# Where the pad rows of a mixture-of-experts block list are sent: between two stages, or inside the block loop

**Trace summary.** How to read it: one execution, slowest core, us unless ns; L and a number is a source line. 1 busy time by engine, 2 the same in 40 slices (tenths; PEclk the granted TensorE clock), 3 DMA queues, 4 the chain that set the end, 5 groups by cost and what they waited for, 6 DMA issues and landing times.

```text
span 586.9 us, 13694 instructions
## 1 busy us (share of the span) xinstructions
PE 532.1 (91%) x3811; PEld 398.4 (68%) x3811; DVE 407.9 (70%) x1192; ACT 340.6 (58%) x865; POOL 380.5 (65%) x471
## 2 busy tenths in 40 slices
PE   8778999999999999999999979726999999998892
PEld 7645677667667777766766656415888888886681
DVE  2856778898788898999989976442555555554472
ACT  2204868768668777876876767621555555531154
POOL 6634675788788888888888643551555555665253
PEclk9967999999999999999999999967999999999897
DMA  8643343564554455455444451116555555552993
GB/s 283 182 137 85 93 129 106 161 195 121 169 150 124 136 153 154 116 145 139 118 115 129 136 199 37 52 62 184 169 174 169 175 165 156 171 164 82 366 352 141
DMA packets 97864, 89.44 MB, mean 152 GB/s; under 512 B 8608, under 2 KB 88224, under 8 KB 97408
## 3 DMA queue, kind: packets, MB, share of 16 engines
q1 hardware_dynamic: 88464, 67.65, 39.1%
q0 software_dynamic: 6864, 18.82, 10.0%
q10 hardware_dynamic: 2464, 2.11, 1.3%
HBM read 40.11 MB, written 27.10 MB: 115 GB/s over the span
## 4 chain that ended last, share of the span: by engine, by line
PE 61%; DVE 11%; POOL 10%; issue 8%; DMA 6%; SPq 2%; ACT 1%; POOLq 0%; ACTq 0%; DVEq 0%
PE ps_score L1213 12%; PE ps_unit L1076 7%; PE ps_score L1049 6%; PE ps_max L1061 6%; PE ps_unit L1227 6%; DVE negmax L746 5%; PE ps_unit L1081 5%; PE ps_score L1205 3%; POOL xs_dram L436 3%; PE ps_score L1097 3%; PE ps_unit L1097 3%; DVE rope_a L761 2%; DMA stacks<-mT 2%; PE ps_score L1114 2%; PE ps_score L1240 2%
## 5 line engine op out<-in xcount | busy, mean ns | idle before, releaser
L746 DVE TENSOR_REDUCE negmax<-ps_max 128x2 f32<-128x512 f32 x256 | 171.9, 684 | 24.2 <-PE ps_max L1061 23.8
L548 ACT ACTIVATE probs<-ps_score 128x512 f32<-128x512 f32 x256 | 148.3, 597 | 43.7 <-PE ps_score L1049 43.0
L522 POOL DMA_INDIRECT ys_dram<-planes,answer_i x79 | 75.8, 959 | 64.6 <-issue 44.5
L1061 PE MATMUL ps_max<-stacks 96*128 96x256 bf16 x512 | 100.6, 279 | 8.9 <-DMA stacks<-planes 4.5
L1049 PE MATMUL ps_score<-stacks 98*128 98x256 bf16 x512 | 99.4, 277 | 4.8 <-DMA stacks<-mT 4.8
L1213 PE MATMUL ps_score<-wgu,V 128*128 x316 | 81.4, 380 | 0.0
L1049 PEld LDWEIGHTS ps_score<-stacks 98*128 98x128 bf16 x512 | 44.3, 98 | 48.0 <-issue 19.1
L436 POOL DMA_INDIRECT xs_dram<-x,slot_i x64 | 63.7, 996 | 16.6 <-issue 16.1
L1061 PEld LDWEIGHTS ps_max<-stacks 96*128 96x128 bf16 x512 | 49.2, 99 | 22.3 <-DVE negmax L746 9.6
L1076 PE MATMUL ps_unit<-xT_b,wqk 128*128 128x256 f32 x240 | 61.8, 404 | 1.1 <-DMA bqk_sb<-in_bqk 1.1
L978 DVE COPY V<-ps_max 128x128 f32<-128x128 f32 x79 | 23.1, 292 | 52.0 <-PE ps_max L1221 52.0
(11 more groups left out here) (183 smaller groups left out, 1013.9 us busy)
## 6 DMA issues: line engine op xcount, KB each, us to landing
stacks<-planes SPq DMA_DIRECT2D x372, 64.0 KB
probs<-xs_dram SPq DMA_DIRECT2D x79, 129.0 KB, 2.2
xT_b<-in_xT SPq DMA_DIRECT2D x16, 256.0 KB, 3.7
wgu<-in_gup SPq DMA_DIRECT2D x8, 512.0 KB, 6.1
xn<-in_x SPq DMA_DIRECT2D x16, 256.0 KB, 3.7
stacks<-ys_dram SPq DMA_DIRECT2D x3, 1024.0 KB, 11.6
wgu<-ys_dram SPq DMA_DIRECT2D x3, 1024.0 KB, 13.4
out<-x SPq DMA_DIRECT2D x6, 512.0 KB, 4.5
```

Source lines behind the costliest of these rows:

```text
L522: pool.indirect_dma_start(out=ys_dram, out_offset=bass.IndirectOffsetOnAxis(ap=answer_i[:, u4:u4 + 1], axis=0), in_=yb[:, u4, :], in_offse ...
L548: nc.scalar.activation(probs[:, pair % 4, 2 * (head % 2):2 * (head % 2) + 2], score_bank(b, head).rearrange("p (k t) -> p k t", k=ST), ACT ...
L746: V_.tensor_reduce(negmax[:, :, h // 8, h % 8], ps_max[:, h % 2], X, ALU.max, negate=True).then_inc(s_red, 1)
L1061: mm = T.matmul(ps_max[:, head % 2, qt, :], stacks[0:QROWS, b % 3, 0, head, qt * P:(qt + 1) * P], stacks[0:QROWS, b % 3, 1, head, :], star ...
```

**Timings so far.**

- runs, us: 579.57, 589.05, 588.95
- median, us: 588.95
- profiled execution, us: 588.76
- its span, us: 586.9
- granted TensorE clock, mean: 0.956
- PE busy: 532.1 us (91%)
- DVE busy: 407.9 us (70%)
- ACT busy: 340.6 us (58%)
- POOL busy: 380.5 us (65%)

**Task.**

```python
x = L0_attn_x                                   # (16, 256, 256)
x = _layernorm(x + _L0_attn_ref(x, ...))        # q, k, v, rope, softmax, out_w
# _L0_ffn_ref(x): E = 16, I = 128, TOPK = 2
logits = x @ gate_w.T
p = sigmoid(logits); p = p / sum(p)
w, idx = top_k(p, TOPK); w = w / sum(w)
gate, up = split(einsum('th,ehf->etf', x, gate_up_proj))
y = einsum('eti,eih->eth', silu(gate) * up, down_proj)
x = _layernorm(x + sum over the two chosen experts of w * y)
```

**Modification.** The eight pads that ScalarE sent before the block loop and the four that SyncE sent before it are moved. SyncE now sends all sixteen, one behind every second load, behind loads 8, 10, ... 38. Before, it sent four of them behind loads 8, 16, 24 and 32.

```diff
-            late_pads = list(range(8, E, 2))
+            late_pads = list(range(E))
             sp.wait_ge(s_pad, 1)
-            for e in range(0, 8, 2):
-                pad(e)
             sp.wait_ge(s_be, 1)
             sp.wait_ge(s_scat, 16 * TOPK * TILES)
             for b in range(NBLK):
                 load(b)
-                if b >= 8 and b % 8 == 0 and late_pads:
+                if b >= 8 and b % 2 == 0 and late_pads:
                     pad(late_pads.pop(0))
...
             act.wait_ge(s_warm, 1)
-
-            act.wait_ge(s_pad, 1)
-            for e in range(1, E, 2):
-                at = act.value_load(pad_i[0:1, e:e + 1], min_val=0, max_val=E * CAP)
-                act.dma_start(xs_dram[bass.ds(at, P), :], pads[e * P:(e + 1) * P, :]).then_inc(s_padded, 16)
```

**Predicted.** It took the last scatter and SyncE's first load to bound the path between attention and experts, and TensorE the block loop. 588.95 - 0.9, with nothing added in or after the loop, gave about 588.0 us, range 579.0 to 590.0.

**After the run.** The kernel now needs 0.91% more time.

| | before | after |
|---|---|---|
| median, us (20 runs each) | 588.56 | 592.80 |
| lowest and highest, us | 579.57, 596.28 | 586.19, 595.80 |
| profiled execution, us | 588.76 | 590.94 |
| its span, us | 586.9 | 589.1 |
| PE busy, us | 532.1 | 534.1 |

The ratio after to before is 1.0091, 95% interval 1.0064 to 1.0118: slower by nearly one per cent, within the 2% band but outside the range given, which ended at 590.0. The medians in this document are of all runs, while a ratio compares only the fast runs of a kernel with the fast runs of the kernel before taken beside it, so the two can differ: here the medians are 4.24 us apart, and the ratio stands for 5.4 us.

What follows compares the result with a forecast made beforehand.

Steps and rivals of the forecast that it cites:

- SyncE's cost: In the block loop, a pad costs SyncE 0.57 us and a load 0.34; 1.25 us per two blocks against TensorE's 3.25.
- Loads run up to eight blocks ahead.: In the block loop, SyncE's loads were taken to run up to eight blocks ahead; no time of its own.
- nothing waits for the last pad: Late in the block loop, last pad behind load 38, load 49 first to wait for pads: eleven blocks between.
- The gain between attention and experts: Between attention and experts, removing the pads' contention for the DMA engines shortens the path by about 0.9 us.
- The scatter itself: Between attention and experts, the last scatter of token rows, undisturbed by pads, lands about 0.6 us sooner.
- The first load: Between attention and experts, SyncE's first load after the last scatter lands perhaps 0.3 us sooner.
- None of the pads' traffic is on the path: In the block loop, twelve more pads, 4.3 us in all, fit into the DMA engines' free time, adding nothing.
- The way to a slower end: In the block loop, added pads delay loads or answer stores; TensorE waits for all 4.3 us, giving about 592 us.
- behind it: After the block loop, nothing changes.

**Why the prediction was wrong.**

**Main cause.** The change made SyncE the slowest engine of the block loop, and the loop 6.28 us longer (139.24 us from TensorE's first block to the start of the last scatter of answers, against 132.96). A pad takes SyncE 1.33 us and a load 1.14, mostly to read the address into a register and to form it, so two loads and a pad take at least 3.61 us, and 3.79 on average over the sixteen pads, where TensorE takes 3.25 for two blocks. Fifteen such periods are 8.1 us too long; the lead of the first loads took up a part, and TensorE waited for the rest. With the pad addresses read before the loop, and the same sixteen DMAs in the same places, SyncE's average fell to 3.31 us, TensorE was busy for 120.00 of 120 us and the stretch was back at 132.97. With register reads alone added to the kernel before, and not one byte, the stretch grew to 144.25 and the kernel to 596.15 us, though a landing of 4.19 us and a granted clock of 0.50 for two microseconds had a part in that.

**The failed step: SyncE's cost.** The prediction set 0.57 us for a pad and 0.34 for a load, 1.25 us for two loads and a pad beside the 3.25 us that TensorE takes for two blocks, and so expected none of it on the path. These are the durations of the DMA instructions alone. The address reads of the same queue count as nobody's busy time and don't stand in the rows it used; the spacing of SyncE's DMAs would have shown them, as the first six loads of the kernel before start from 404.0 to 409.6 us, 1.12 us apart. The true sum was at least 3.61 us, nearly three times what was set, and on the other side of the bound.

The Trainium skill, "DMA: Bandwidth & Descriptors", section "Issuing engines are not separate DMA queues", holds that spreading DMAs over several issuing engines saves only the sequencer's time to initiate them, and that this is usually small beside the DMA itself. Here it was that time that mattered: 1.14 us a load against a landing of 2.1 to 2.5 us at the median. As buffers allow up to eight loads in flight, the landing can be hidden and the initiation can't. The Trainium skill, "Perfetto Trace Analysis", section "DMA Instruction — HWDGE (DVE, Sync)", says that the reported span of such an instruction begins when its semaphores are satisfied and ends when the sequencer is free for the next one. The trace agrees on the end, as the next address read starts 0.04 us behind the DMA instruction (433.19 + 0.35 to 433.58). The span holds 0.35 of the 1.14 us of that load, and 0.75 lie before it.

**"Loads run up to eight blocks ahead."** They may, but only an engine with time to spare gets there. Before, SyncE waited 10.6 us for free buffers between 410 and 480 us; after, 0.5 us. A bound set by buffers is no lead. In the changed kernel the first pad went out at 408.7 us behind nine loads, when TensorE had begun its sixth block. That nothing waits for the last pad, as eleven blocks lie between, held: no wait for pads shows.

**The gain between attention and experts** was right in mechanism and set too low: 0.9 us forecast, 1.60 us measured (from the start of the last scatter to TensorE's first block 5.81 us against 7.41). The scatter itself landed after 2.51 us instead of 4.24, 1.73 us sooner where 0.6 was forecast. The forecast had misread its row: it took 3.66 us for an undisturbed scatter of answers, from 538.07 to 539.33 + 2.40, but that is from the start of the last but one to the landing of the last. The last one took 2.40 us, and 4.24 - 2.40 = 1.84 us would have been close. The first load brought 0.15 us of the 0.3 forecast (2.22 us to the first block against 2.37), and 0.28 us were lost between the landing and load 0. The last scatter landed after 2.51 and 2.59 us in the two kernels with no pad beside it where its landing can be read, after 3.55 with eight, and after 4.24 and 4.89 with twelve.

**"None of the pads' traffic is on the path"** held in the main: with all sixteen pads in the loop and the addresses read early, the DMA engines' share was 0.60 over 120 us without an idle moment of TensorE. Block loads did land later while pads ran, a median of 2.5 us against 2.2, and once SyncE has no lead that reaches TensorE; its share of the 6.28 us was not measured by itself. The way to a slower end that was named, TensorE waiting for 4.3 us of pad transfers, came to nearly the right time, 592 us, by a wrong mechanism, and that is luck.

**The sum**: 588.95 - 0.9 was forecast. By the two traces it is -1.60 us between the stages, +6.28 in the loop and +1.35 behind it, which the prediction put at nothing. That is +6.03 us, and with attention, which was 3.83 us shorter in this one trace, +2.2 us, the difference of the spans (589.1 - 586.9). Kernels with the same instructions differ by more than that in attention, so it isn't credited to the change. The medians differ by 4.24 us, and the ratio's interval is 3.8 to 6.9 us.

Still open: why the granted clock behind the loop was lower after the change, and how the 3.75 us that one pad behind every third load cost in the loop (136.71 against 132.96) split between SyncE's time, 4.96 us for three loads and a pad against 4.88 for three blocks, and late landings. With one pad in four loads, none among the first eight, the cost was gone (133.02).

**What to carry to other kernels.**

Cost a queue by the spacing of its instructions where it waits for nothing, register reads included, and not by the duration of its DMA instructions. Take the average over the whole stretch, not one period, and compare it with the period of the engine that it feeds. An idle-looking engine that feeds a pipeline has a budget: here its wait for free buffers, 10.6 us in 70, told how much. If work must go there, read the addresses while it waits for something else, or send the extra work more thinly.

**What the runs showed of the hardware that was not expected.**

- Reading one address from SBUF into a SyncE register and forming it took about 0.55 us each time (three took 1.65 us, and twelve times three of them made the kernel 1.4% slower), more than the 0.34 us of the load's DMA instruction itself.
- Sixteen DRAM to DRAM pads of 129 KB, in a loop that kept the DMA engines at a share of 0.60, cost TensorE nothing as long as SyncE kept up; twelve of them beside one indirect scatter took its landing from 2.5 to between 4.2 and 4.9 us.
